# Latent attention: softmax sums inverted in 16 columns, values in 32-column tiles by pair, first transfers in another order

## What was changed

- `v_own` holds 32 columns for each head: 16 of values and 16 of ones. The four (batch, head) results of a pair take four tiles of 32 columns of TensorE, and `attend` runs once for each pair, its four key tiles spread between the next head's fills. `probs_t` has three buffers where it had two, and the ring of score banks three where it had four.
- ScalarE copies the pair's bank to `raw`. A transfer takes one row of sums of each of the four tiles and lays the four times 512 sums out as 128 x 16; VectorE inverts these 16 columns; a transfer lays them out again as 4 x 512; a matmul with a 4 x 128 selector spreads them into a bank; VectorE multiplies once for each pair; four transfers carry the result to `ctx`.
- The first transfers are issued in another order: the first pair's queries on ScalarE's queue, the shift of head 0 right after the second pair's keys, that of head 1 after its queries; the loads of the next layer (`nxt.load`) come when head 2 begins. The values' matmuls are spread among the first maxima.
- `keep_busy` adds 8 matmuls with an unused result before the first head and 26 behind the last.
- The causal blocks (L1960) are as before.

```diff
-    WIDE = 2 * TILE
+    VALUE = 2 * HD
+    TILES = BATCH * PAIR
...
-    SLOTS, AHEAD, RING, MAX_RING = 3, 2, 4, 2
+    SLOTS, AHEAD, PROBS, RING, MAX_RING = 3, 2, 3, 3, 2
+    SPREAD_BANK, MAX_BANK, VALUE_BANK, TURN_BANK = 3, 4, 6, 7
...
+            def lay(eng, p, b, made):
+                for j in range(PAIR):
+                    tile, to = (b * PAIR + j) * VALUE, p % 4 * TILE + j * HD
+                    eng.dma_start(ctx[to:to + HD, p // 4, b * SEQ:(b + 1) * SEQ], normal[tile:tile + HD, :]).then_inc(made[p % 2], 16)
...
+                def gather_sums(p):
+                    sp.wait_ge(evacuated, p + 1)
+                    sp.dma_start(sums[:, p % 2, :], raw[HD::VALUE, p % 2, :].rearrange("t (c e) -> t c e", e=TILES * SEQ // P)
+                                 ).then_inc(gathered[p % 2], 16)
+                def lay_rows(p):
+                    sp.wait_ge(inverted, p + 1)
+                    sp.dma_start(inv_rows[:, p % 2, :].rearrange("t (c e) -> t c e", e=TILES * SEQ // P), inv[:, p % 2, :]
+                                 ).then_inc(rowed[p % 2], 16)
+                def lay_context(p):
+                    sp.wait_ge(normalised, p + 1)
+                    lay(sp, p, 0, laid)
...
                 stage_k(sp, 1, everything, staged[1])
+                stage_shift(0)
                 stage_q(sp, 1, 0, everything, staged[1])
-                for n in range(AHEAD):
-                    stage_shift(n)
+                stage_shift(1)
                 stage_k(sp, 2, everything, staged[2])
                 stage_q(sp, 2, 0, everything, staged[2])
-                for n in range(HEADS - AHEAD):
-                    stage_shift(n + AHEAD)
-                    p = n // PAIR + SLOTS
-                    if n % PAIR and p < PAIRS:
-                        wait_slot(sp, p)
-                        stage_k(sp, p, everything, staged[p % SLOTS])
-                        stage_q(sp, p, 0, everything, staged[p % SLOTS])
+                for n in range(HEADS):
+                    q = n // PAIR
+                    if n % PAIR == 0 and 1 <= q < PAIRS - SLOTS + 1:
+                        sp.wait_ge(scores_made, n * NF)
+                        stage_k(sp, q + SLOTS - 1, everything, staged[(q + SLOTS - 1) % SLOTS])
+                        stage_q(sp, q + SLOTS - 1, 0, everything, staged[(q + SLOTS - 1) % SLOTS])
+                    if n % PAIR and q >= 1:
+                        gather_sums(q - 1)
+                    if n % PAIR and q >= 2:
+                        lay_context(q - 2)
+                    if n % PAIR and q >= 1:
+                        lay_rows(q - 1)
+                    if n + AHEAD < HEADS:
+                        stage_shift(n + AHEAD)
...
+                def attend(p, kt):
+                    if kt == 0:
+                        pe.wait_ge(exped, PAIR * (p + 1) * NF)
+                        if p:
+                            pe.wait_ge(evacuated, p)
+                    for b in range(BATCH):
+                        for j in range(PAIR):
+                            n, tile, chunk = PAIR * p + j, (b * PAIR + j) * VALUE, chunk_at[b, kt]
+                            mm = nc.tensor.matmul(bank[VALUE_BANK][tile:tile + VALUE, kt * P:SEQ], v_own[:, b * QT + kt, n, :],
+                                                  probs_t[:, n % PROBS, chunk:chunk + SEQ - kt * P], start=kt == 0, stop=kt == QT - 1)
+                    if kt == QT - 1:
+                        mm.then_inc(valued, 1)
+                def spread_inverse(p):
+                    pe.wait_ge(rowed[p % 2], (p // 2 + 1) * 16)
+                    if p:
+                        pe.wait_ge(normalised, p)
+                    else:
+                        pe.wait_ge(select_made, 1)
+                    nc.tensor.matmul(bank[SPREAD_BANK], select[:], inv_rows[:, p % 2, :], start=True, stop=True).then_inc(spread, 1)
...
                 for n in range(HEADS):
                     for i in range(NF):
                         score_fill(n, i)
                         if n + AHEAD < HEADS:
                             max_fill(n + AHEAD, i)
-                    if n:
-                        attend(n - 1)
+                        if n % PAIR == 0 and n > 0:
+                            if i >= 2:
+                                attend(n // PAIR - 1, i - 2)
+                            if i == NF - 1:
+                                attend(n // PAIR - 1, QT - 1)
+                            if i == NF - 1 and n >= 2 * PAIR:
+                                spread_inverse(n // PAIR - 2)
                     if n + AHEAD < HEADS:
                         turn_shift(n + AHEAD)
-                attend(HEADS - 1)
+                for kt in range(QT):
+                    attend(PAIRS - 1, kt)
+                spread_inverse(PAIRS - 2)
+                keep_busy(nc, env, bank[0], 16)
+                spread_inverse(PAIRS - 1)
+                keep_busy(nc, env, bank[0], 10)
...
+                def evacuate(p):
+                    act.wait_ge(valued, p + 1)
+                    if p >= 2:
+                        act.wait_ge(normalised, p - 1)
+                    nc.scalar.activation(raw[:, p % 2, :], bank[VALUE_BANK], ACT.Copy).then_inc(evacuated, 1)
...
                 def invert(p):
-                    dve.wait_ge(valued, PAIR * p + PAIR)
+                    dve.wait_ge(gathered[p % 2], (p // 2 + 1) * 16)
+                    if p >= 2:
+                        dve.wait_ge(rowed[p % 2], p // 2 * 16)
+                    nc.vector.reciprocal(inv[:, p % 2, :], sums[:, p % 2, :]).then_inc(inverted, 1)
+
+                def normalise(p):
+                    dve.wait_ge(spread, p + 1)
                     if p:
-                        dve.wait_ge(ctx_read, p)
-                    nc.vector.reciprocal(inv[:], bank[6]).then_inc(inverted, 1)
-                def context(p, b):
...
+                        dve.wait_ge(laid[(p - 1) % 2], ((p - 1) // 2 + 1) * PAIR * 16)
+                        dve.wait_ge(pool_laid[(p - 1) % 2], ((p - 1) // 2 + 1) * PAIR * 16)
+                    nc.vector.tensor_tensor(normal[:], raw[:, p % 2, :], bank[SPREAD_BANK], ALU.mult).then_inc(normalised, 1)
```

More of the change, by code:

```diff
@@ L1856, in _ @@
+                def lay_context(p):
+                    sp.wait_ge(normalised, p + 1)
+                    lay(sp, p, 0, laid)
                 sp.wait_ge(zeroed, SLOTS)
                 for half in range(2):
[L1858 to L1861, removed]
+                    sp.wait_ge(nope_low, 2 * half + 1)
+                    sp.wait_ge(rope_low, 2 * half + 1)
+                    stage_k(sp, 0, half_cols(half), first_k[half])
@@ L1876, in _ @@
+                gather_sums(PAIRS - 1)
+                lay_context(PAIRS - 2)
+                lay_rows(PAIRS - 1)
+                lay_context(PAIRS - 1)
+                for i in range(2):
+                    sp.wait_ge(laid[i], PAIRS // 2 * PAIR * 16)
             @block.tensor
@@ L1901, in _, with values @@
                     last.then_inc(rope_made, 1)
[L1902 to L1905, removed]
+                def values(t):
+                    if t == 0:
+                        pe.wait_ge(by_tables, 6)
+                    elif t == 4:
+                        pe.wait_ge(nope_low, 4)
+                        pe.wait_ge(by_tables, 8)
+                    last = nc.tensor.matmul(bank[V_BANKS[t // 2]][:, t % 2 * D:(t % 2 + 1) * D], latent[:, t * P:(t + 1) * P],
                                             w_t[:, 2, 2:4, :].rearrange("p c e -> p (c e)"), start=True, stop=True)
@@ L1913, in max_fill @@
                     g = n * NF + i
-                    out = bank[RING + g % MAX_RING]
+                    out = bank[MAX_BANK + g % MAX_RING]
                     if g >= MAX_RING:
@@ L1961, in score_fill @@
                     last.then_inc(scores_made, 1)
[L1963 to L1975, removed]
@@ new lines, in spread_inverse @@
+                def spread_inverse(p):
[5 more added lines that the diff above has]
+                    nc.tensor.matmul(bank[SPREAD_BANK], select[:], inv_rows[:, p % 2, :], start=True, stop=True).then_inc(spread, 1)
+                for t in range(0, 2):
+                    values(t)
+                for i in range(2):
+                    max_fill(0, i)
@@ L1980, in _ @@
+                for t in range(2, 6):
+                    values(t)
+                for i in range(2, NF):
+                    max_fill(0, i)
+                for i in range(3):
                     max_fill(1, i)
                 turn_shift(0)
-                for i in range(2, NF):
+                for i in range(3, NF):
                     max_fill(1, i)
+                for t in range(6, NT):
+                    values(t)
+                keep_busy(nc, env, bank[SPREAD_BANK], 4)
                 turn_shift(1)
+                keep_busy(nc, env, bank[SPREAD_BANK], 4)
@@ L2029, in read_v @@
                 def read_v(t):
+                    if t == 0:
```

(7 more changed lines are left out.)

133 lines of the change are left out of this document (79 added, 54 removed).

## What the kernel has to compute

```python
kv_d = lin(x, W_kvD)
q_d = lin(x, W_qD)
k_c = lin(kv_d, W_kU)
q_c = lin(q_d, W_qU)
v = lin(kv_d, W_vU)
k_r = rope_interleaved(lin(x, W_rk))
q_r = rope_interleaved(lin(q_d, W_rq))
...
scores = jnp.einsum('bqhd,bkhd->bhqk', q, k) * scale
scores = jnp.where(causal[None, None], scores, -jnp.inf)
probs = jax.nn.softmax(scores, axis=-1)
attn = jnp.einsum('bhqk,bkhd->bqhd', probs, v).reshape(B, T, C)
return lin(attn, W_o)
```

## The kernel as it stood

| | before |
|---|---|
| time, median of 3 | 1644.98 us (1642.86 to 1645.4) |
| the profiled execution's own time | 1648.84 us |
| its span | 1646.8 us |
| PE busy | 1503.4 us (91%) |
| DVE busy | 1056.7 us (64%) |
| ACT busy | 828.2 us (50%) |
| mean granted TensorE clock | 0.952 of full speed |

### Profiler output for the unedited kernel

The page is one execution under the profiler, slowest core; times in us unless marked ns, Lnnn a source line. Parts: engine busy times, 40 slices in busy tenths (PEclk is TensorE's granted clock), DMA queues, the critical chain, the costliest instruction groups (busy, mean ns, idle before and its releaser), DMA issues. The chain is left out here.

```text
span 1646.8 us, 26904 instructions
## 1 busy us (share of the span) xinstructions
PE 1503.4 (91%) x9413; PEld 1234.7 (75%) x9413; DVE 1056.7 (64%) x2131; ACT 828.2 (50%) x1863; POOL 459.6 (28%) x473
## 2 busy tenths in 40 slices
PE   8799989999999999998687779889999999996987
PEld 6678878788779788886354448678888888885966
DVE  3665456566565554445566654578888888886975
ACT  4433346565565433334233335366666666665634
POOL 0145535255243064554313034010111111101300
PEclk9799999999999999999778879999999999998999
DMA  4321110000001463310644130100000000001000
GB/s 153 109 65 52 52 52 20 20 0 19 0 1 40 141 154 86 102 52 0 123 40 44 16 71 1 56 20 20 11 10 19 19 10 10 19 1 53 1 1 26
DMA packets 66167, 69.49 MB, mean 42 GB/s; under 512 B 22881, under 2 KB 55873, under 8 KB 66089
## 3 DMA queue, kind: packets, MB, share of 16 engines
q1 hardware_dynamic: 63064, 62.73, 14.5%
q0 software_dynamic: 2176, 4.43, 2.0%
q10 hardware_dynamic: 848, 1.31, 0.2%
HBM read 59.77 MB, written 1.21 MB: 37 GB/s over the span
## 5 line engine op out<-in xcount | busy, mean ns | idle before, releaser
L2539 ACT ACTIVATE diff_att_probs<-psum,diff_att_neg_max 128x512 f32<-128x512 f32 x256 | 174.6, 696 | 30.0 <-DVE diff_att_neg_max L2603 30.0
L2603 DVE TENSOR_REDUCE diff_att_neg_max<-psum 128x2 f32<-128x1024 f32 x128 | 153.2, 1218 | 29.0 <-PE psum L2429 28.9
L1447 POOL TENSOR_TENSOR gqa_att_probs<-gqa_att_probs,gqa_att_inv_sum 128x128 f32<-128x128 f32 (+3 forms) x128 | 88.3, 723 | 159.0 <-DVE gqa_att_inv_sum L1581 159.0
L2450 PE MATMUL psum<-x_feat,diff_att_mixed_t 128*128 128x128 f32 x1024 | 126.0, 277 | 0.9 <-ACT diff_att_mixed_t L2545 0.8
L2450 PEld LDWEIGHTS psum<-x_feat,diff_att_mixed_t 128*128 128x128 f32 x1024 | 122.8, 193 | 4.6 <-issue 1.9
L2111 DVE CUSTOM_DVE_ANT_0 mla_att_masked<-psum,mla_att_mask 128x512 f32<-128x512 f32 (+3 forms) x128 | 57.9, 486 | 58.3 <-PE psum L1931 57.6
L553 POOL TENSOR_TENSOR ahead_w_hi<-ahead_w,ahead_zeros 128x512 fp32r<-128x512 f32 x16 | 16.6, 1040 | 281.8 <-DMA ahead_w<-in_L_attn_Wv 281.7
L1542 ACT ACTIVATE gqa_att_probs<-psum,gqa_att_neg_max 128x128 f32<-128x128 f32 (+3 forms) x128 | 66.5, 526 | 55.2 <-DVE gqa_att_neg_max L1575 55.2
L1068 POOL TENSOR_TENSOR top_scaled<-top_scaled,top_wb 128x512 f32<-128x512 f32 x48 | 65.2, 1365 | 85.1 <-DVE top_scaled L1044 78.8
L2615 DVE SCALAR_TENSOR_TENSOR diff_att_mixed<-diff_att_probs,diff_att_ratio 128x512 f32<-128x512 f32 x128 | 87.7, 748 | 1.1
L1044 DVE TENSOR_TENSOR top_scaled<-top_gate,psum 128x512 f32<-128x512 f32 x48 | 32.9, 686 | 78.2 <-PE psum L101 56.4
(11 more groups left out here) (496 smaller groups left out, 4818.9 us busy)
## 6 DMA issues: line engine op xcount, KB each, us to landing
top_wb<-top_w_dram SPq DMA_DIRECT2D x16, 384.0 KB, 4.2
golden_wb<-golden_w_dram SPq DMA_DIRECT2D x8, 512.0 KB, 5.1
top_wb<-top_w_dram SPq DMA_DIRECT2D x16, 256.0 KB, 4.3
ahead_w_nat<-in_L_ffn_w SPq DMA_DIRECT2D x16, 192.0 KB, 3.0
ahead_w_nat<-in_L_ffn_v SPq DMA_DIRECT2D x16, 192.0 KB, 4.6
top_down_w<-in_L_ffn_w SPq DMA_DIRECT2D x1, 3072.0 KB, 12.0
mla_att_k_feat<-mla_att_parts SPq DMA_DIRECT2D x21, 128.0 KB
golden_down_w<-in_L_ffn_Wd SPq DMA_DIRECT2D x1, 2048.0 KB
```

Source lines behind the costliest of these rows:

```text
L1447: last = nc.gpsimd.tensor_tensor(tile, tile, inv_sum[:, s, qt:qt + 1].to_broadcast([P, (qt + 1) * P]), ALU.mult)
L2450: last = nc.tensor.matmul(bank[6][:, qt * P:(qt + 1) * P], mixed_t[:, u % 2, kt, qt * P:(qt + 1) * P], v_tok[:, head, b * QT + kt, :], sta ...
L2539: last = nc.scalar.activation(probs[:, qt, m, :], bank[2 * (qt % 2) + m], ACT.Exp, bias=neg_max[:, qt, m:m + 1], accum_out=row_sum[:, qt, ...
L2603: nc.vector.tensor_reduce(neg_max[:, qt, :], psum[:, 2 * (qt % 2):2 * (qt % 2) + 2, :], AX.X, ALU.max, negate=True).then_inc(maxed, 1)
```

## Measured

Change in run time: +0.4%.

| | before | after |
|---|---|---|
| median of 20 runs | 1645.08 us (1641.39 to 1647.2) | 1650.46 us (1644.43 to 1661.28) |
| ratio | | 1.004, 95% interval 1.0023 to 1.0056 |
| span of the profiled execution | 1646.8 us | 1643.7 us |
| its PE / DVE busy | 1503.4 / 1056.7 us | 1515.2 / 1030.0 us |

The kernel became 0.4% slower where 2.7% less was forecast, and its runs spread: the fastest, 1644.43 us, had a mean granted clock of 0.950, the slowest, 1661.28 us, one of 0.936. The profiled execution, 1645.77 us, lies near the lower end; even in it the layer is 4.9 us longer, while the rest of the program took 8.0 us less than before.

A forecast was written before the change was run, and what follows sets the result against it. TensorE was taken to set the loop's pace, held up once per pair by VectorE. About 43 us saved in the loop and 6 at the start, against some 4 more at the end, gave 45 less: 1600 us, 8 in 10 between 1582 and 1620.

The forecast's parts named there:

- A pair of heads will take 14 us where it took 20, which gives 43 us in the loop.: Loop: pairs fall from 20 to 14 us; 5.5 to 6 us saved on seven to eight pairs, about 43 us.
- VectorE's reciprocal holds TensorE up, and its idle time of 4.6 us goes.: Loop: VectorE loses some 3.9 us per pair, so TensorE's 4.6 us of idle time should nearly go.
- Four tiles of 32 columns halve the values' time.: Values' matmuls in the loop: four tiles side by side should halve their roughly 6.4 us per pair.
- The first transfers' order gains 6 us.: Layer start: head 0 waits 7.4 us for its shift behind other transfers; about 6 us of that goes.
- The end costs 4 us more.: Layer end: the chain from copy to last transfer replaces 4.7 us of VectorE and costs some 4 us more.
- The way to a slower kernel: VectorE waits in order for the gathered sums, and TensorE with it.: Loop: sums queue behind the next pair's staging; pairs take 21 us, kernel about 1655 us; chance of slower 0.08.

## Afterwards

### Why the prediction was wrong

The forecast was 1600 us; the kernel took 1650.46. The main cause: by giving a pair's values in one place the change leaves every second head without any, and where these heads end TensorE's granted clock falls from 1.0 to 0.50 (2.4 to 1.2 GHz). In heads 1 to 13 its mean was 0.65 where it was 0.82, pairs of heads took up to 22.1 us, and the saved waits were paid back in slower matmuls. With the values given by head again and everything else of the change kept, the mean was 0.91, an undisturbed pair took 13.4 us and the kernel 1622.8 us.

- *A pair of heads will take 14 us where it took 20, which gives 43 us in the loop.* This is the step that failed. TensorE's waits did go, from 24.7 to 9.2 us in a stretch of 100 us. But the step carried durations over as if a matmul's length were fixed: it put the clock at nothing, although the windows before showed 0.76 and 0.84. A head without values took 5.6 us at full clock and 8.1 us at half, with the same 26 matmuls. From head 0's end to head 13's end the change gained 3.9 us, not the 36 to 39 that 5.5 to 6 us per pair would have given. Two added matmuls of 512 columns ahead of each score fill brought the mean to 0.97 and a pair to 16.8 us; work was added, and the loop went faster than in the changed kernel (113.7 against 119.2 us). At full clock the forecast of 14 us was sound: with a burst of values and one added matmul per fill undisturbed pairs took 14.1 us. Its other figure was not: 20 us was the length of the windows that were read, and a pair took 18.9 us on average.
- *VectorE's reciprocal holds TensorE up, and its idle time of 4.6 us goes.* Right in direction, and in size by luck. With the reciprocal cut from 512 to 16 columns in the kernel before, the other columns left out, the time fell from 1642.88 to 1601.55 us, 41.3 us less. But of the 28.8 us that heads 1 to 13 gave, only some 17 were waits; 12 were the same matmuls at a mean clock of 0.94 instead of 0.82, which the forecast did not count.
- *Four tiles of 32 columns halve the values' time.* True: the widest of these matmuls were busy for 15.0 us instead of 24.4, even at a lower clock; the matmul that spreads the inverted sums took 1.4 us per pair where 0.9 was guessed. The saved streaming is not the cause by itself. With two tiles at a time, streaming as before, but still by pair, the clock's mean was 0.79 and a late pair took 17.3 us; with the four tiles in one unbroken burst 0.73 and 17.1 us.
- *The first transfers' order gains 6 us.* True for the order alone, and lost later: in the kernel before it let head 0 end 5.7 us earlier, but head 3 then took 19.0 us instead of 13.2, because the next layer's loads now ran beside the refills of the staged slots; in sum nothing (ratio 0.9998). In the changed kernel head 0 ended only 2.6 us earlier: the wait of 7.4 us for its shift went, but the wait for the first queries grew from 3.0 to 11.1 us. VectorE's mask and selector, made first of all in the layer, probably cost a part: with them behind the tables, and three more edits, head 0 ended another 1.9 us earlier.
- *The end costs 4 us more.* From head 13's end to the next layer it cost 11.4: some 1.3 in the last two heads, which ran at half clock for 10 of their 17 us, and 10.2 in the chain behind them (15.9 us instead of 5.7). With the last transfers moved off GpSimd's queue the wait between the last multiply and the next layer fell from 8.7 to 4.2 us; the rest is the longer chain.
- *The way to a slower kernel: VectorE waits in order for the gathered sums, and TensorE with it.* Not what happened in the changed kernel, where VectorE waited 5.6 us for them in the whole layer, 2.9 at most at once. But the danger was real, from the next layer's loads and not from the staging: with the values by head these sums came 9.1 us late in head 3, beside the loads, and with a burst of values, one added matmul per fill and the loads moved to head 10, 9.9 us late in head 11.

The Trainium skill, page "TensorE: Matmul & The Clock Gate", section "What's actually happening", says that "the default state is throttled, and activity releases the throttle". By that rule work taken out of a head can cost clock. The traces agree: added work raised the loop's mean from 0.65 to 0.97, and the granted clock here is 1.0 or 0.50.

The Trainium skill, page "Trainium Kernel Development and Optimization", section "Performance Expectations", calls matmul busy time a bad metric for how close a kernel is to its limit, as matmuls are pipelined. The traces agree that it misleads, here because of the clock: TensorE was busy for 18.7 us in 20 in the stretch where it finished the fewest matmuls.

Open: what exactly in a value-free head drops the clock. It is not its wait for VectorE alone, as heads with waits of 1.3 us (one added matmul per fill) and 1.8 us (values in every head) ran at 1.00. With added matmuls in those heads alone the runs went from 1628 to 1644 us, so they are not the only place. And the runs of the changed kernel differ (1644 to 1661 us) with their mean granted clock (0.951 to 0.935); what sets it from run to run is not shown.

### What to carry to other kernels

Before a removed wait is counted as gained, look at the granted clock of the stretch, and ask whether what is left still keeps TensorE streaming in every part of the loop; work that can be spread evenly should not be gathered in every second turn. Taking the wait away without thinning the stream is the safer form: copying the bank out and cutting the reciprocal into four pieces among other work gave 1615.34 us (ratio 0.9832), and with the start and the loads seen to 1606.39 us (0.9775). A bulk load moved from one place to another takes its price along, so look for the small urgent transfers that it meets there. Issued in four parts, the loads no longer delayed the gathered sums, but some 8 us were still lost beside them.

### What was not expected of the hardware

- In the changed kernel TensorE stayed at a granted clock of 0.50 from 861 to 909 us while its rows show it busy for 18.7 us in 20, with no idle gap above 1.3 us. In another kernel odd heads with gaps of 1.8 us ran at 1.00, so it was not idle gaps alone that kept the clock down.
- Adding two matmuls without use to each of the 80 score fills made heads 1 to 13 5.5 us shorter in the profiled executions (113.7 against 119.2 us).
- A layer whose last transfers went by GpSimd's queue ended 4.5 us later than with the same transfers on ScalarE's (8.7 against 4.2 us from the last multiply to the next layer).
